# Half-row maxima ahead of the first scores, taken over two PSUM banks per instruction

### What does this kernel compute?

```python
    q = _rope(q)
    k = _rope(k)
    scale = 1.0 / jnp.sqrt(jnp.asarray(Dh, dtype=x.dtype))
    scores = jnp.einsum('blhd,bmhd->bhlm', q, k) * scale
    attn = jax.nn.softmax(scores, axis=-1)
    out = jnp.einsum('bhlm,bmhd->blhd', attn, v).reshape(B, L, D)
```

### Which lines change?

In the part that stands alone (80 maxima), VectorE takes one reduction for every two tiles: it waits until both banks of `turn0` or `turn1` are filled, reduces 1024 columns to one maximum, and frees both banks at once. The result goes into the first of the two columns; the second column is set to the least float by two GpSimd memsets at the start of the stage, so that the join still works. The join waits for these memsets. TensorE's instructions and waits are the same as before, and from the 81st maximum on VectorE takes one bank per instruction as before.

```diff
+LEAST = -3.4028234663852886e38
...
             dve.wait_ge(turn_free, last_maximum(bb, uu) + 1)
+            dve.wait_ge(least_set, 2)
             dve.tensor_tensor(m.maxima[:, :], m.half_maxima[:, uu % 2, 0, :], m.half_maxima[:, uu % 2, 1, :], ALU.max)\
                 .then_inc(maxima_joined, 1)
...
-        if kind == "max":
+        if kind == "pair":
+
+            dve.wait_ge(turn_full, n + 2)
+            dve.tensor_reduce(m.half_maxima[:, uu % 2, 0, j // NC:j // NC + 1], m.mx[n % 4 // 2][:, :], AX.X, ALU.max)\
+                .then_inc(turn_free, 2)
+        elif kind == "max":
             dve.tensor_reduce(m.half_maxima[:, uu % 2, j % NC, j // NC:j // NC + 1], src, AX.X, ALU.max)\
                 .then_inc(turn_free, 1)
...
-            for turn in [t for part in first_turns() for t in part]:
+            alone, *ahead = first_turns()
+            for turn in alone:
+
+                if turn[0] != "max":
+                    turn_dve(dve, 0, 0, n, turn)
+                elif n % 2 == 0:
+                    turn_dve(dve, 0, 0, n, ("pair", *turn[1:]))
+                n += len(own_turns([turn]))
+            for turn in [t for part in ahead for t in part]:
                 turn_dve(dve, 0, 0, n, turn)
                 n += len(own_turns([turn]))
...
+            pool.memset(m.half_maxima[:, 0, 1, :], LEAST).then_inc(least_set, 1)
+            pool.memset(m.half_maxima[:, 1, 1, 0:EARLY // 2 // NC], LEAST).then_inc(least_set, 1)
             finish_pool(pool)
```

More of the change, by code:

```diff
@@ L992, in attention_stage @@
     maxima_joined = m.sem("maxima_joined")
+    least_set = m.sem("least_maxima_set")
     shift_made = m.sem("shift_made")
```

### Where does the old version spend its time?

How to read it: one execution, slowest core, us unless ns; L and a number is a source line. 1 busy time by engine, 2 the same in 40 slices (tenths; PEclk the granted TensorE clock), 3 DMA queues, 4 the chain that set the end, 5 groups by cost and what they waited for, 6 DMA issues and landing times. The chain is left out here.

```text
span 1103.8 us, 16514 instructions
## 1 busy us (share of the span) xinstructions
PE 967.4 (88%) x5702; PEld 444.9 (40%) x5702; DVE 883.7 (80%) x1836; ACT 681.7 (62%) x1507; POOL 209.6 (19%) x274
## 2 busy tenths in 40 slices
PE   2559857799999999999999999999999998965980
PEld 2559834212333333333333333333333334444980
DVE  5737768899989989899999998998999984555672
ACT  1147636504777777777777777777777775733860
POOL 2471567600000000000000000000000000137155
PEclk9999968757999999999999999999999999986995
DMA  9934414931102012010110220201202000054544
GB/s 301 217 123 122 133 34 148 266 133 45 34 12 45 2 45 45 1 45 24 23 45 2 44 44 2 46 8 38 45 1 46 2 1 3 1 150 127 153 138 115
DMA packets 96780, 77.63 MB, mean 70 GB/s; under 512 B 14505, under 2 KB 79045, under 8 KB 96709
## 3 DMA queue, kind: packets, MB, share of 16 engines
q1 hardware_dynamic: 92613, 68.32, 23.3%
q0 software_dynamic: 4096, 8.40, 2.5%
HBM read 43.96 MB, written 31.06 MB: 68 GB/s over the span
## 5 line engine op out<-in xcount | busy, mean ns | idle before, releaser
L1105 DVE TENSOR_REDUCE half_maxima<-turn 128x1 f32<-128x512 f32 x1024 | 626.4, 681 | 64.2 <-PE turn L1064 64.2
L1230 ACT ACTIVATE shared<-scores 128x512 f32<-128x512 f32 x1004 | 512.0, 602 | 215.6 <-PE scores L1155 214.6
L1064 PE MATMUL turn<-k_stacks,q_stacks 96*128 96x512 bf16 x1024 | 388.7, 400 | 8.7 <-DMA k_stacks<-k_parts 6.4
L1155 PE MATMUL scores<-q_stacks,k_stacks 99*128 99x512 bf16 x1004 | 359.7, 380 | 2.0 <-ACT shared L1230 1.0
L1064 PEld LDWEIGHTS turn<-k_stacks,q_stacks 96*128 96x128 bf16 x1024 | 100.0, 98 | 251.6 <-DVE half_maxima L1105 154.5
L1155 PEld LDWEIGHTS scores<-q_stacks,k_stacks 99*128 99x128 bf16 x1004 | 97.6, 97 | 130.0 <-ACT shared L1230 73.4
L1169 PE MATMUL av<-shared,v_group 128*32 128x512 f32 x1024 | 123.1, 598 | 0.0
L1169 PE MATMUL av<-shared,rope_tables 128*32 128x512 f32 x1024 | 123.1, 598 | 0.0
L1332 POOL TENSOR_TENSOR maxima_negated<-zeros,maxima 128x32 f32<-128x32 f32 x16 | 4.0, 253 | 476.2 <-DVE maxima L1089 476.2
L384 POOL DMA_INDIRECT attn_tokens<-slots_out,slot_indices x64 | 63.9, 998 | 76.9 <-DMA slots_out<-scratch 53.8
L267 POOL DMA_INDIRECT slots_in<-attn_tokens,slot_indices x64 | 64.2, 1003 | 64.9 <-DVE slot_indices L338 46.1
(11 more groups left out here) (154 smaller groups left out, 765.4 us busy)
## 6 DMA issues: line engine op xcount, KB each, us to landing
q_stacks<-q_parts SPq DMA_DIRECT2D x16, 576.0 KB
k_stacks<-k_parts SPq DMA_DIRECT2D x48, 192.0 KB
scratch<-slots_in SPq DMA_DIRECT2D x20, 384.0 KB, 3.8
slots_out<-scratch SPq DMA_DIRECT2D x20, 384.0 KB, 2.6
q_parts<-shared SPq DMA_DIRECT2D x18, 256.0 KB, 4.2
q_parts<-attn_tokens SPq DMA_DIRECT2D x18, 256.0 KB, 5.4
slots_in<-zeros SPq DMA_DIRECT2D x2, 1920.0 KB, 13.0
shared<-in_L_ffn_w_dram SPq DMA_DIRECT2D x2, 1792.0 KB, 11.0
```

What stands on the lines that cost most here:

```text
L1064: last = pe.matmul(out, m.qs[0:SHIFT, uu, h, qt * P:(qt + 1) * P], m.ks[0:SHIFT, uu, h, c * HALF:(c + 1) * HALF], start=True, stop=True)
L1105: dve.tensor_reduce(m.half_maxima[:, uu % 2, j % NC, j // NC:j // NC + 1], src, AX.X, ALU.max)\
L1155: pe.matmul(bank[:, :], m.ks[0:KROWS, u, h, s * P:(s + 1) * P], m.qs[0:KROWS, u, h, c * HALF:(c + 1) * HALF], start=True, stop=True).then_ ...
L1230: act.activation(m.probs[:, s % 2, h, c * HALF:(c + 1) * HALF], bank[:, :], ACT.Exp, scale=SCALE).then_inc(exp_done, 1)
```

### How fast was the old version?

| what | before |
| --- | --- |
| profiled execution, span | 1105.51 us, 1103.8 us |
| TensorE matmul, VectorE, ScalarE busy in the span | 967.4, 883.7, 681.7 us |
| all 1024 half-row maxima (line 1105) on VectorE | 626.4 us, 681 ns from start to end of one |
| TensorE busy and granted clock, 274 to 300 us | 26.00 of 26.00 us, 1.00 |
| TensorE busy and granted clock, 342 to 900 us | 556.32 of 558.00 us, 1.00 |

### Did it help?

The kernel needs nearly the same time, 0.16% more.

The changed kernel takes 1106.72 us (median of 20 runs, 1104.08 to 1109.29), the kernel before 1105.01 us (median of 20, 1102.69 to 1108.21). The ratio is 1.0016, with a 95% interval of 1.0009 to 1.0023: about 1.7 us more. The profiled execution took 1107.61 us, its span is 1105.9 us.

A forecast was written before the change was run, and what follows sets the result against it. VectorE was taken to set the pace in the stretch, starving a little on two buffers, and TensorE behind it; pair pace, first wait and the tile ahead of the scores gave about 1.2 us more: 1106.3 us, from 1103.6 to 1108.3.

The forecast's parts named there:

- The saving of the wide instruction: VectorE, first 80 maxima: a pair of tiles needs 1.13 us in place of 1.20; forty pairs give back 2.6 us.
- The pitch: Pair starts on VectorE every 1.18 to 1.25 us, starving a little; forty pairs change the stretch by -0.8 to +2.0 us.
- The start: At the first tiles: VectorE's first reduction now waits for a second tile, which costs 0.43 us.
- The end of the stretch: The tile just ahead of the first scores now waits for a whole pair, some 0.3 to 0.8 us later.
- the wait named there for the shift rows: Before the first scores: the shift rows, until now last by 0.17 us, move with the join.
- One to one to the end: Behind the first scores TensorE is full, so what is lost or won before them should reach the end in full.
- The memsets: On GpSimd: the two memsets fall into the engine's idle time.

### Why was the prediction right?

The prediction was 1106.3 us, a little slower than before and most likely within 0.2%; measured are 1106.72 us, 1.0016 of before (1.0009 to 1.0023).

**The main cause.** Taking two banks with one reduction turns four buffers into two. TensorE, at its lower level (granted clock 0.50, 1.2 GHz) all through this stretch, needs 1.22 us from the end of a pair's reduction to the moment when that pair is reduced again (from 211.97 to 213.19 us at the first pair). With the reduction itself, 1.23 us, one round of a pair's banks is 2.45 us. In that time VectorE takes two pairs, which by itself it would do in 2 x 1.13 = 2.26 us. It therefore stands for 0.19 us at every second pair, and that outweighs the 0.13 us that the wide instruction saves in two pairs. Three runs show it. A third buffer of two idle banks took the wait away (every step 1.13 us) and the kernel to 1103.37 us. Tiles of half the width, which shorten the refill and leave the two buffers as they are, did the same: 1.13 us, 1102.70 us. And the paired waits with the old narrow reductions, without the wide instruction, took 1108.47 us.

**The saving of the wide instruction** was put at 0.065 us per pair (1.13 us in place of 1.20), from a fixed cost of that size and a column at 1/0.96 ns. With three buffers the pitch is 1.13 us, so this holds; per column it is (1.13 - 0.598) / 512 = 1.04 ns. The Trainium skill, in "VectorE: DVE Perf Modes", section "The perf-mode tier table", lists `tensor_reduce` at one element per cycle for every operand; the trace agrees, and two banks in one instruction bring no more than one fixed cost. The Trainium skill, in "VectorE: DVE Perf Modes", section "The TRN2 errata", gives 120 cycles plus the columns for a VectorE operation that reads PSUM and writes SBUF; at its 0.96 GHz that is an estimate of 0.66 us for 512 columns and 1.19 us for 1024, where the traces have 0.68 and 1.21 to 1.22. The saving is not the whole 120 cycles (0.125 us), as one instruction starts 0.08 us before the one ahead of it has ended.

**The pitch** was forecast at 1.18 to 1.25 us per pair, by adding up release, second matmul and the time to a reader's start; it is 1.226 (28 pairs between the weight loads at 212.02 and 246.35 us).

**The start** was put at 0.43 us later, the time of one more tile, and is 0.53. The rest, about 0.1 us, lies between the end of the second tile and the reduction. All kernels that wait in pairs show it at the start (1.15 to 1.18 us after the first tile with full tiles). It stands in the refills too: in the first one the second tile ended at 213.07 us and the reduction began 0.12 us later, where the first reduction of the kernel before began 0.04 us after its tile had ended. So, as an estimate from these rows, some 0.08 of the 0.19 us of waiting is this delay. VectorE passes two waits there, one for each tile; a kernel with the second one alone was not run, so the cause stays open.

**The end of the stretch** was forecast as 0.3 to 0.8 us later, since the tile just ahead of the first scores waits for a whole pair. From transposition to first scores it is 6.77 us in place of 6.09, 0.68 more; the wait for a whole pair is 0.53 of it, as a wide reduction takes 1.21 us and a narrow one 0.68. That this wait alone made the scores late is not shown. In the same profile the shift rows came later by as much: their store landed 2.8 us after its issue in place of 2.1, and they let the scores' weight load go at 259.01 us, 0.06 us ahead of the scores. Either would have put the first scores where they are. One reading beside it was wrong: that the shift rows had been the last to come, by 0.17 us. The first scores start 0.40 to 0.42 us after the tile ahead of them in the kernel before, in the change and with the third buffer alike, which is TensorE's own step at its lower level; the wait named there for the shift rows was no wait for them. It is one only where the stretch was shortened by half tiles.

**One to one to the end**, from the first scores on, was right in the main: 1.88 us were lost at the first scores, 2.18 at the first product, nothing from 300 to 900 us, and the medians differ by 1.7. The 0.30 us between the two go with a later rise of the clock, for which the forecast had no term. Before, the granted clock was 0.98 from 261 to 262 us, from 3.4 us behind the first scores on; in the change it was still 0.50 from 262 to 263 and 0.75 from 263 to 264 us, 3.9 to 4.9 us behind them. No run tells why it rose later.

**The sum.** The forecast of 1.2 us is lower by half a microsecond, and it is not the sum of its terms: at their middles (0.6 for the pitch, 0.43 for the start, 0.55 for the tile ahead of the scores) they make 1.6. The mis-sized term is the pitch. At the middle of its range, 1.215 us against 1.20, forty pairs cost 0.6 us; at the measured 1.226 against 2 x 0.598 = 1.196 they cost 1.2. Up to the first scores the rows give 0.53 for the start, 0.53 for the whole pair and about 1.1 for the 38 pairs ahead of it, and about 0.3 come back around the join and the transposition (2.38 us from one to the other in place of 2.51). That the time came out so near is in part luck.

**The memsets** were said to fall into idle time. They take 0.13 and 0.10 us at 207.5 us, 42 us before the join that needs them, and the kernel with paired waits and no memsets is slower still.

### What carries over to other kernels?

Making an instruction wider over a ring of buffers also makes the ring shorter: compare the producer's whole way, from the release of a buffer to its reader's next start, with the consumer's time on the other buffers, at the clock that the producer is granted in that stretch. Here 0.065 us saved per pair was lost to a wait of 0.19 us at every second pair. Where buffers of a later stage lie idle, a third buffer made of them can turn the loss into the gain that was meant (1106.72 to 1103.37 us). The ends still cost: the first start waits for a full wide buffer (0.53 us), and whoever waits for one bank to come free waits for the whole wide instruction (1.21 us in place of 0.68).

### What was unexpected?

The clock of TensorE stayed at 0.50 from 212 to 246 us with the tiles 0.598 us apart (34.00 of 34.00 us busy in the records, though each tile only takes a step of 0.43 us) as well as with pauses between pairs (28.90 of 34.00 us busy with two buffers, 31.48 with three). It rose only after the first scores, where tile followed tile at 0.43 us without a pause. The Trainium skill, in "TensorE: Matmul & The Clock Gate", section "A second HAM failure mode: psum-queue depth-cycling", tells of a clock that goes up and down where TensorE pauses at its PSUM queue; no going up and down is seen here, as the level in this stretch is 0.50 throughout.
